# Adding the shared expert's product to the base rows: from ScalarE and GpSimd to VectorE, in the first dispatch

**Profiler page.** One profiled execution on the slowest core, in us unless ns is written; L12 is line 12 of the kernel. 1 busy time (PEld: TensorE's weight loads), 2 busy tenths in 40 slices (PEclk: granted clock), 3 DMA queues, 4 the chain that ended last, 5 costly groups with the idle time before them and its releaser, 6 DMA issues.

```text
span 2143.5 us, 32644 instructions
## 1 busy us (share of the span) xinstructions
PE 1973.5 (92%) x11134; PEld 1676.5 (78%) x11134; DVE 1316.8 (61%) x3475; ACT 1082.9 (51%) x1989; POOL 1115.4 (52%) x1251
## 2 busy tenths in 40 slices
PE   6996899599999999999999999999999976988987
PEld 4665888578888888888888888888888864887854
DVE  5996666455566566576576575575665443554467
ACT  6873666344445445454454454454454433555653
POOL 6775676344254555545545645646535316566500
PEclk9998999899999999999999999999999987999999
DMA  8434889790022022032121210110100303888787
GB/s 281 150 129 141 285 291 294 254 299 21 1 99 79 21 98 80 21 99 60 40 94 35 70 45 25 50 40 21 60 11 21 116 10 71 258 283 302 244 301 242
DMA packets 236407, 270.09 MB, mean 126 GB/s; under 512 B 25489, under 2 KB 186322, under 8 KB 236242
## 3 DMA queue, kind: packets, MB, share of 16 engines
q1 hardware_dynamic: 207570, 200.79, 29.0%
q0 software_dynamic: 28672, 67.22, 9.5%
HBM read 150.35 MB, written 117.57 MB: 125 GB/s over the span
## 4 chain that ended last, share of the span: by engine, by line
PE 63%; DVE 7%; ACT 4%; issue 3%; another core or an unknown queue 2%; POOL 1%; DMA 1%; ACTq 0%; DVEq 0%; SPq 0%; POOLq 0%
PE attention_ring L1992 21%; PE attention_acc L2022 14%; PE attention_acc L2012 8%; PE attention_acc L2256 2%; DVE attention_hid_l L1708 2%; PE attention_work L2101 2%; PE attention_work L2105 2%; PE attention_work L2085 2%; PE attention_work L2068 2%; PE attention_acc L2244 2%; PE attention_ring L2201 2%; PE attention_ring L2244 1%; PE attention_ring L2231 1%; PE attention_work L1980 1%
## 5 line engine op out<-in xcount | busy, mean ns | idle before, releaser
L1708 DVE TENSOR_TENSOR attention_hid_l<-attention_gelu,attention_hid_h 128x512 fp32r<-128x512 f32 x384 | 284.5, 741 | 463.9 <-ACT attention_gelu L1351 265.5
L1348 ACT ACTIVATE attention_hid_h<-attention_ring,home_b 128x512 fp32r<-128x512 f32 x384 | 264.1, 688 | 545.1 <-PE attention_ring L1992 462.4
L1351 ACT ACTIVATE attention_gelu<-attention_ring,home_b 128x512 f32<-128x512 f32 x384 | 261.5, 681 | 0.0
L1992 PE MATMUL attention_ring<-attention_n_t_h,home_w_h 128*128 128x512 f32 x512 | 204.0, 398 | 1.6 <-DVE attention_n_t_l L1700 1.6
L2022 PE MATMUL attention_acc<-attention_hid_h,home_w_h 128*128 128x512 f32 x512 | 201.9, 394 | 2.9 <-DVE home_room L1725 1.3
L1992 PE MATMUL attention_ring<-attention_n_t_h,home_w_l 128*128 128x512 f32 x512 | 199.9, 390 | 0.0
L2022 PE MATMUL attention_acc<-attention_hid_l,home_w_h 128*128 128x512 f32 x512 | 199.6, 390 | 0.0
L1992 PE MATMUL attention_ring<-attention_n_t_l,home_w_h 128*128 128x512 f32 x512 | 199.6, 390 | 0.0
L2022 PE MATMUL attention_acc<-attention_hid_h,home_w_l 128*128 128x512 f32 x512 | 199.3, 389 | 0.0
L1190 POOL DMA_INDIRECT home_room<-expert_rows,routing_slots x128 | 136.4, 1066 | 93.1 <-issue 53.3
L1326 POOL DMA_INDIRECT token_rows<-home_room,attention_gelu x128 | 130.4, 1018 | 96.0 <-ACT home_room L1447 60.8
(11 more groups left out here) (309 smaller groups left out, 5262.3 us busy)
## 6 DMA issues: line engine op xcount, KB each, us to landing
experts_w<-in_L_ffn_w SPq DMA_DIRECT2D x64, 256.0 KB
expert_rows<-experts_y SPq DMA_DIRECT2D x64, 256.0 KB
slot_rows<-const_zeros SPq DMA_DIRECT2D x16, 1024.0 KB
token_rows<-const_zeros SPq DMA_DIRECT2D x16, 1024.0 KB
home_room<-in_L_ffn_w SPq DMA_DIRECT2D x64, 256.0 KB
home_room<-slot_rows SPq DMA_DIRECT2D x64, 256.0 KB
final_y_rows<-token_rows SPq DMA_DIRECT2D x32, 512.0 KB, 6.4
dispatch_x_in<-in_L_attn_x SPq DMA_DIRECT2D x16, 512.0 KB, 6.1
```

Source lines behind the costliest of these rows:

```text
L1348: act.activation(hid[n % PARTS][0][:, :], ring[n % RING][:, :], ACT.Gelu, bias=b1[:, m, c:c + 1])
L1351: act.activation(gelu[n % GELUS][:, :], ring[n % RING][:, :], ACT.Gelu, bias=b1[:, m, c:c + 1]).then_inc(ring_free, 1)
L1708: dve.tensor_tensor(hid[n % PARTS][1][:, :], gelu[n % GELUS][:, :], hid[n % PARTS][0][:, :].bitcast(fp32), ALU.subtract).then_inc(hid_read ...
L1992: last = pe.matmul(ring[n % RING][:, :], w1[m][wp][:, k, c * P:(c + 1) * P], rows_t[xp][:, k, :], start=(q == 0), stop=(q == 2 * len(TERMS ...
```

**Timings so far.**

| | us |
|---|---|
| median of 3 runs | 2138.32 |
| lowest and highest run | 2135.52 and 2140.71 |
| span of the profiled execution | 2143.5 |
| of it, from 25 us to the end of the first dispatch | 163.6 |

**Reference program.**

```
h = layernorm(x);  n = rmsnorm(h) * rms_w
shared = (silu(n @ sw_gate) * (n @ sw_up)) @ sw_down
x = x + 0.5 * (moe_out + shared + h)
```

**Change tried.** VectorE gets two `scalar_tensor_tensor` instructions of 128x512 for each group: PSUM times 0.5 plus `base`, in place. ScalarE's copy, GpSimd's addition and the SBUF tile `shared` go. The two instructions signal `half_added` and `base_ready`, and the store of `base` and the next `down` wait for both. `add_shared` of g-1 stands at the end of VectorE's turn g, behind L453; that of the last group stands behind the last `places_at` and ahead of the small steps.

```diff
-        shared = [sb(f"shared{s}", [P, GT, D]) for s in range(F)]
...
             def store_base(g):
+                sp.wait_ge(half_added, g + 1)
                 sp.wait_ge(base_ready, g + 1)
...
-            def add_shared(g):
-                pool.wait_ge(based, GT * (g + 1))
-                pool.wait_ge(shared_copied, 2 * (g + 1))
-                rows_b = base[g % RB][:, :, :]
-                pool.tensor_tensor(rows_b, rows_b, shared[g % F][:, :, :], ALU.add).then_inc(base_ready, 1)
...
-                if g:
-                    add_shared(g - 1)
-            add_shared(GROUPS - 1)
...
-            def shared_out(g):
-                act.wait_ge(down_ready, g + 1)
-                if g >= F:
-                    act.wait_ge(base_ready, g - F + 1)
-                for k in range(2):
-                    act.activation(shared[g % F][:, 2 * k:2 * k + 2, :], ps_down[k][:, :, :], ACT.Copy, scale=0.5).then_inc(shared_copied, 1)
...
+            def add_shared(g):
+                dve.wait_ge(based, GT * (g + 1))
+                dve.wait_ge(down_ready, g + 1)
+                rows_b = base[g % RB]
+                dve.scalar_tensor_tensor(rows_b[:, 0:2, :], ps_down[0][:, :, :], 0.5, rows_b[:, 0:2, :], ALU.mult, ALU.add).then_inc(half_added, 1)
+                dve.scalar_tensor_tensor(rows_b[:, 2:4, :], ps_down[1][:, :, :], 0.5, rows_b[:, 2:4, :], ALU.mult, ALU.add).then_inc(base_ready, 1)
...
                 places(g)
+                if g:
+                    add_shared(g - 1)
             places_at(GROUPS - 1)
+            add_shared(GROUPS - 1)
...
             def down(g):
                 pe.wait_ge(hidden_ready, g + 1)
                 if g:
-                    pe.wait_ge(shared_copied, 2 * g)
+                    pe.wait_ge(half_added, g)
+                    pe.wait_ge(base_ready, g)
```

More of the change, by code:

```diff
@@ L204, in dispatch @@
         at_place_ready, token_ready, lists_added = sem("at_place_ready"), sem("token_ready"), sem("lists_added")
-        down_ready, shared_copied, base_ready = sem("down_ready"), sem("shared_copied"), sem("base_ready")
+        down_ready, half_added, base_ready = sem("down_ready"), sem("half_added"), sem("base_ready")
         exp_ready, gap_ready, finished = sem("exp_ready"), sem("gap_ready"), sem("finished")
@@ L376, in _ @@
                 tokens(g)
-                if g:
-                    shared_out(g - 1)
                 if g + 3 < GROUPS:
@@ L382, in _ @@
             act.activation(gap_all[:, :], gap_all[:, :], ACT.Exp).then_inc(exp_ready, 1)
-            shared_out(GROUPS - 1)
         @block.vector
```

**After the run.** The changed kernel takes 2125.3 us (median of 6 runs, 2120.66 to 2129.81) against 2136.0 for the kernel before (6 runs, 2130.92 to 2140.71). Of these 3.0 us, 2.3 are the kernel before, whose median was 2138.3 in the three runs that the forecast started from and is 2136.0 in six: the gain is 10.7 us, where 10.0 was forecast. The profiled execution spans 2128.1 us, where the one before spanned 2143.5.

A forecast was written before the change was run, and what follows sets the result against it. VectorE was taken to bound the first dispatch, with 2.1 us of each turn a stall. Terms -9.7 + 1.0 + 0 - 1.3 = -10.0 took 2138.3 to 2128.3 us; the forecast's own range was 2125 to 2132, overall 2122.5 to 2135.

The forecast's parts named there:

- turn from group 1 to 2: Early dispatch turn without a stall: the added instructions take it from 8.14 to 9.2 us, +1.0.
- 11 turns, group 2 to 13: Middle of the first dispatch: 110.89 us becomes 11 x 9.20 = 101.2, so -9.7.
- two turns behind group 13: Late dispatch: 17.63 us becomes TensorE's 2 x 9.03 = 18.06, less its earlier gain: 0, within 0.5.
- last maxima to the end of the lists: Dispatch end: L439 and L483 lose 2.1 us each, the last `down` path adds 0.8; L496 ends 1.3 earlier.
- The stall: VectorE's L417 waits for GpSimd's addition L294: 2.26 us would become 0.15, 2.11 off each turn.
- The turn: VectorE's dispatch turn: 7.97 us without the stall plus 1.20 for two additions, 9.17, rounded up to 9.20.
- TensorE's pace: TensorE's own turn taken as 9.03 us; the rival had it pace at 9.52, total 2132 to 2134, chance 0.15.
- The pair held by L274: Rival: the two new additions wait for GpSimd's L274, turn 10.4 us, total 2142.8, chance 0.07.
- The waits costed at nothing: Dispatch: additions waiting for `down`, `down` for the previous group's addition, and extra SyncE and TensorE waits would cost nothing.
- the rival of the clock staying up: Start of the experts: the granted clock would not fall after TensorE's standstill, total 2123.7 us, chance 0.04.
- The sum: Dispatch terms -9.7 + 1.0 + 0 - 1.3 = -10.0 us, carried unchanged to the program's end.
- the stages behind unchanged: Sign of a right forecast: everything after the first dispatch keeps its length, so the 10.0 us carries over.

The follow-up runs named there:

- change once more: The changed kernel unaltered, measured and profiled again on another chip: 2134.12 us, ratio 0.9933 to the kernel before.
- the pair ahead of the places: The changed kernel with VectorE's two additions moved behind the hidden rows, ahead of `places`: 2121.5 us, ratio 0.9927 to the kernel before.
- the one from SBUF: The changed kernel, but ScalarE copies the halves to SBUF and VectorE adds them from there: 2155.12 us, ratio 1.0028 to the kernel before.
- the kept tile: The changed kernel with an unused SBUF tile of the removed one's size, keeping later tiles' places: 2127.63 us, ratio 0.9947 to the kernel before.
- the subtraction on GpSimd: The kernel with VectorE's additions ahead of `places`, its difference of the two best logits moved to GpSimd: 2123.8 us, ratio 0.993 to the kernel before.

**Why the prediction was right.**

The likeliest case came, by its mechanism. That the total came so near, 10.7 us for 10.0, is in part luck: in the first pair of profiles the dispatch gave 8.2, and the rest of the span, forecast as unchanged, was 7.2 shorter. The terms, each from the starts of VectorE's maxima (L413, now L394) and the end of the lists, us against the profile before:

| Term | predicted | first profile after | change once more |
|---|---|---|---|
| turn from group 1 to 2 | +1.0 | +2.4 | +1.0 |
| 11 turns, group 2 to 13 | -9.7 | -9.5 | -9.4 |
| two turns behind group 13 | 0 | -0.6 | -0.6 |
| last maxima to the end of the lists | -1.3 | -0.6 | -1.4 |
| start of group 1 | none | 0.0 | +0.4 |
| dispatch ends | -10.0 | -8.2 | -10.0 |

The two turns behind group 13 gave 0.6, just outside the 0.5 that was allowed.

*The stall.* L417 at 0.15 in all groups was forecast; 0.143 came. That GpSimd's addition made it is shown both ways: it goes when the addition alone goes, and comes back when an addition on idle tiles is put in. The Trainium skill (SBUF — State Buffer, "SBUF: two separate sides") describes an instruction of GpSimd that reads SBUF and one of VectorE with two SBUF inputs as excluding each other for a whole instruction. The runs agree: 2.26, 1.08 and 1.80 us when held, and not held, at 0.68, with one input in PSUM. The `tensor_scalar` that were held as well, L439 and L484, lie outside its reason of two SBUF inputs; the sum took L439's 2.1 us off as a stall all the same, and rightly.

*The turn.* 7.97 + 1.20 = 9.17, taken as 9.20; measured 9.22. The distance of 0.60 was the right choice over 0.68. The 11 turns took 146.20 - 44.78 = 101.42, forecast 101.2.

*TensorE's pace.* The 9.03 held, as the run without the addition shows; the rival of 9.52 is out. One sign given for it was the wrong way round: gate and up (L524) waiting for the hidden rows, 0.56 us in the kernel before, is VectorE's pace. The two limits lie 0.19 apart, so more work taken from VectorE's turn has at most that to give.

*The pair held by L274.* It doesn't happen, and would have with both inputs in SBUF: that run ends 0.3% above the kernel before.

*The waits costed at nothing.* In the middle that was right: L440 waited 2.0 us in all 16 groups together, and that is the last group's wait. At the end, too: the 180.05 of the sum is where the pair of group 14 ends (178.78 + 0.60 + 0.68, but for 0.01), so the 2.79 that the last `down` waits for that pair stood in it, and the wait is no loss against before, where `down` waited 2.49 for ScalarE. Counted from the last maxima, `down` starts at 8.39 us (171.66 - 163.27) where the sum had 9.17 (180.05 - 170.88). The last L417 had been held as well, 1.66 us for 0.14 now, and the sum left that out.

*The size of the last `down`* is what the sum had wrong: it kept the old 1.95, and `down` takes 3.34, 2.53, 3.75, 2.51 and 3.75 in the five profiles of the change, against 1.96 to 1.97 in the three of before. So the end gave 0.6 in the first profile in place of 1.3. The windows of that `down`, in the first profile, in the change once more, with the addition left out, and with the idle addition:

```profile
171.66:175.00 3.34, 3.34 (x11) 2.66 (x12) 1.41 (x8) 0.15 (x1) 0.00 (x0) 0.58 0.44 157
...
170.64:173.17 2.53, 2.53 (x10) 1.95 (x11) 1.42 (x8) 0.16 (x1) 0.00 (x0) 0.75 0.58 207
...
168.97:172.40 3.43, 3.42 (x11) 2.75 (x12) 3.00 (x13) 1.42 (x2) 0.10 (x1) 0.57 0.43 153
...
180.12:182.09 1.97, 1.97 (x12) 1.67 (x13) 1.42 (x8) 0.16 (x1) 0.00 (x0) 1.00 0.61 218
```

Duration times granted clock is 1.94, 1.90, 1.96 and 1.97: it is the clock that makes `down` long, as all or part of it runs at the lower level. The wait ahead does not settle whether the clock falls. After the same 2.79 it stays at 1.00 with the idle addition; after 2.49 it falls with the addition left out and stays up in the three profiles of before. What settles it is not shown. With the pair ahead of the places the wait is 0.42 and `down` takes 1.97.

*The clock in the experts* fell as before, and the rival of the clock staying up is out. The standstill ahead of it is 12.17, where some 11 was forecast and 12.44 stood before; in the other four profiles of the change it is 10.73 to 10.93.

*The sum.* Against the first profile of before, the dispatch gave 8.2, 10.0 and 7.5 in the profiles of the first three runs of the change; by their ratios the whole program gained 10.9 (interval 7.7 to 14.1), 14.4 (11.4 to 17.4) and 14.1 (10.3 to 18.0). The middle of each interval lies 3 to 7 us above what its dispatch shows, and two of the three lie wholly above it. In the run without the addition the dispatch gives 12.9 and the program 12.5, in the one from SBUF they lose 5.4 and 6.0: there the dispatch accounts for all. So the carrying of the dispatch's gain to the end is shown, and "the stages behind unchanged" is not.

Where the rest comes from stays open. In the profiles taken in turn on one chip the rest of the span is 1944.5 and 1941.3 against 1947.3 and 1946.0, 3.8 less in the mean, while two profiles of one kernel differ by up to 3.2. The difference lies in the attention and what follows, whose code is the same: from the first instruction on `attention_acc` to the end 1694.2 and 1694.0 against 1697.4 and 1699.8. On the chip of the kept tile, though, four kernels that are alike there took 1694.5 to 1702.6. One pattern is left: the four runs that keep SBUF tiles of the removed size at that place (addition left out, idle addition, from SBUF, tile kept) gain -0.6 to 1.4 us more than their dispatch shows, the five without such tiles 2.7 to 6.6. As each of these figures has an interval of 2.5 to 4.3 us to either side and rests on one profile of the dispatch, it is a lead and not shown.

**What to carry to other kernels.**

Look among the instructions of the fullest engine for tiny ones with long durations: busy time holds waiting too, and four numbers that take 2.26 us are a stall that ends with somebody else's instruction. When work moves between GpSimd and VectorE, ask of each VectorE instruction whether two of its inputs lie in SBUF and what GpSimd runs beside it (`tensor_scalar` were held without that); the same adding cost 0.19 us a turn from PSUM and 1.3 from SBUF. Before an instruction is moved off the fullest engine for its duration, see whether it stands in a wait that would be there without it.

**What was not expected of the hardware.**

The granted clock fell from 34 to about 37.7 us in three of five profiles of the change (ends of the dispatch 180.06, 180.76, 180.38) and stayed at 1.00 in the other two (178.24, 178.15). It also fell in the runs from SBUF, with the pair ahead of the places and with the subtraction on GpSimd, and stayed up in the three profiles of before and in the other three runs. It comes before any instruction that the change adds. TensorE waits 0.94 us for turned rows shortly ahead of it, at 31.3 to 32.2, but it does so in all five and in the kernel before; no run here tells why the clock falls in one execution and not in the next. By the early turn it costs 1.4 us of VectorE's time.

In the three profiles of the change with the early fall the clock is at the lower level when the last `down` starts (3.34 to 3.75), in the two without it falls more than 1 us later, while `down` runs (2.51 and 2.53). Whether the two falls are linked stays open: in the run without the addition the clock stayed up early, and `down` took 3.43.
